# A graph layer's edge sort: the first chunk's places packed without padding, and a third of the second sort's tile operands made on ScalarE as steps in two further PSUM banks

**Trace summary.** How to read it: one execution, slowest core, us unless ns; L and a number is a source line. 1 busy time by engine, 2 the same in 40 slices (tenths; PEclk the granted TensorE clock), 3 DMA queues, 4 the chain that set the end, 5 groups by cost and what they waited for, 6 DMA issues and landing times. The chain is left out here.

```text
span 1994.8 us, 27369 instructions
## 1 busy us (share of the span) xinstructions
PE 1523.0 (76%) x6558; PEld 884.5 (44%) x6558; DVE 1369.3 (69%) x3735; ACT 710.5 (36%) x1954; POOL 982.7 (49%) x969
## 2 busy tenths in 40 slices
PE   4699995668777776365565658887693999999997
PEld 2255542233333333033333325554482766666665
DVE  8999897889999998376666657666781433444344
ACT  4488890008788785000000002111281222222221
POOL 0000006777777777777777777777263111111111
PEclk7599997779999999565555558778555999999999
DMA  6980013333333333833333334444465122223200
GB/s 189 175 152 33 33 35 85 100 98 96 98 98 96 99 98 99 87 119 98 101 99 100 99 112 134 130 128 127 139 228 163 39 97 97 105 97 102 101 9 5
DMA packets 101501, 204.49 MB, mean 103 GB/s; under 512 B 19795, under 2 KB 64761, under 8 KB 99393
## 3 DMA queue, kind: packets, MB, share of 16 engines
q0 software_dynamic: 49488, 131.52, 23.7%
q1 hardware_dynamic: 43164, 64.16, 12.3%
q10 hardware_dynamic: 8700, 7.07, 1.3%
HBM read 157.43 MB, written 49.89 MB: 104 GB/s over the span
## 5 line engine op out<-in xcount | busy, mean ns | idle before, releaser
L511 POOL DMA_INDIRECT w<-xn_parts,idx x830 | 853.5, 1028 | 260.9 <-issue 234.0
L1018 DVE TENSOR_TENSOR XA<-XA,bank 128x257 f32 x878 | 367.7, 419 | 278.6 <-PE bank L765 248.6
L764 PE MATMUL bank<-w,S 128*128 (+1 forms) x878 | 292.5, 336 | 293.4 <-SPq L461 119.1
L764 PEld LDWEIGHTS bank<-w,S 128*128 128x128 f16 x878 | 92.5, 105 | 515.7 <-issue 301.3
L765 PE MATMUL bank<-w,S 128*128 (+1 forms) x878 | 296.9, 341 | 0.0
L1800 POOL DMA_INDIRECT out<-ob,tok x64 | 66.4, 1038 | 401.1 <-DVE ob L1786 384.8
L596 ACT ACTIVATE LV<-LH,v 125x128 f16<-125x128 f16 x600 | 182.1, 387 | 194.0 <-DVE LH L1268 193.7
L1724 PE MATMUL bank<-w,ht 128*117 128x256 f32 (+1 forms) x1024 | 223.7, 379 | 0.0
L1713 PE MATMUL bank<-xt,w 128*128 128x468 f32 (+1 forms) x512 | 214.7, 578 | 0.8 <-ACT xt L1738 0.8
L1748 ACT ACTIVATE ht<-bank,b1c 128x468 f32<-128x468 f32 (+1 forms) x128 | 85.7, 669 | 333.2 <-PE bank L1713 333.2
L1724 PEld LDWEIGHTS bank<-w,ht 128*117 128x117 f32 (+1 forms) x1024 | 188.8, 186 | 30.5 <-issue 0.4
(11 more groups left out here) (290 smaller groups left out, 2330.9 us busy)
## 6 DMA issues: line engine op xcount, KB each, us to landing
w<-f SPq DMA_DIRECT2D x16, 1024.0 KB, 7.6
w<-xn_parts,idx POOLq DMA_INDIRECT x830, 2.8
expert_rows<-XA SPq DMA_DIRECT2D x2, 6296.5 KB, 64.2
xb<-expert_rows SPq DMA_DIRECT2D x8, 1028.0 KB, 11.2
xb<-expert_rows SPq DMA_DIRECT2D x8, 939.7 KB
XA<-x SPq DMA_DIRECT2D x6, 1024.0 KB, 5.6
xn_parts<-w POOLq DMA_DIRECT2D x12, 512.0 KB, 3.4
work<-x ACTq DMA_DIRECT2D x48, 128.0 KB, 2.3
```

The source lines that it names most:

```text
L511: pool.indirect_dma_start(ring[:, o:o + 2 * D], None, tab, bass.IndirectOffsetOnAxis(ap=idx[:, t:t + 1], axis=0)).then_inc(s_g[t % RING], 16)
L764: pe.matmul(psA[t % AR][:, 0:AGW], lhs, ring_high[:, ds(o, AGW)], start=True, stop=True)
L1018: v.tensor_tensor(XA[:, ds(o, AGW)], XA[:, ds(o, AGW)], psA[t % AR][:, 0:AGW], ALU.add).then_inc(s_ev, 1)
```

**Timings so far.**

| | before |
|---|---|
| time, median of 3 (lowest to highest) | 1993.53 us (1993.17 to 1998.12) |
| profiled execution: its own time, its span | 1996.49 us, 1994.8 us |
| busy: TensorE, VectorE, ScalarE, GpSimd | 1523.0, 1369.3, 710.5, 982.7 us |
| gathers (L511), count and mean on GpSimd | 830, 1028 ns |
| first and last gather start | 305.8, 1410.9 us |
| additions to XA (L1018), count and mean | 878, 419 ns |
| first sort: value copies on ScalarE start | 95.0 to 300.3 us |
| second sort: value copies on ScalarE start (L596) | 451.2 to 786.2 us |

**Task.**

```python
# x: (6250, 256); 100000 edges (src, dst), both drawn from 0..6249
xn = layernorm(x)
agg = segment_sum(xn[dst], src, 6250); cnt = segment_sum(1, src, 6250)   # edge_index = (src, dst): src is summed into
gnn = xn @ W1.T + b1 + (agg / max(cnt, 1)) @ W2.T + b2
k, v = per_head_layernorm(xn, kln), per_head_layernorm(xn, vln)          # 8 heads of 32
mix = xn @ (k.T @ v / 6250 per head) + xn
x = x + gnn + mix
x = x + experts(layernorm(x))     # top 1 of 8 experts, 256 -> 1024 -> 256, capacity 977 rows each
```

**Modification.** Chunk 0's places are dense too: 344 tiles in 392 items, with the place step, the turning and picking of sources and the ring's bookkeeping that chunk 1 had. In the second sort, every third column's tile operand is made by ScalarE as sign(n - tile - 0.5), a step; TensorE sums these columns in two banks of their own, and the decode takes the difference of neighbouring places and adds half of it to the other banks' sums. The operations of TensorE for a column stay two products. The plan's costs and its end are set anew.

```diff
-    for cols, padded in ((352, True), (448, False)):
-        tiles = (cols * EP + NB * (P - 1)) // P if padded else -(-cols * EP // P)
+    for cols in (352, 448):
+        tiles = -(-cols * EP // P)
...
 VEVERY = 4
+STEP_EVERY = 3
 
 COLS0, COLS1 = CHUNKS[0][1], CHUNKS[1][1]
-T0 = CHUNKS[0][3]
-DENSE = -(-COLS1 * EP // P)
-ITEMS = DENSE + NB - 1
-IW = -(-ITEMS // SB) * SB
+DENSE = tuple(-(-c[1] * EP // P) for c in CHUNKS)
+ITEMS = tuple(n + NB - 1 for n in DENSE)
+IW = tuple(-(-n // SB) * SB for n in ITEMS)
+T0, G0 = ITEMS[0], DENSE[0]
 AHEAD = 16
 WMAX = max(c[1] for c in CHUNKS)
-TMAX = max(T0, IW)
+TMAX = max(IW)
...
-    costs = [430] * NB + [3500, 7000, 4000] + [1100] * (NB + RB1) + [700] * 5 + ([1070] + [350] * (LB - 1)) * (COLS1 // LB) + [1300] * REST + [3000]
+    costs = [430] * NB + [3500, 7000, 4000] + [1100] * (NB + RB1) + [700] * 5 + [
+        (720 if k % LB == 0 else 0) + (20 if by_steps(k) else 350) for k in range(COLS1)] + [1300] * REST + [3000]
...
-        while k < len(costs) and spent < total * (t + 1) // (T0 - RING):
+        while k < len(costs) and spent < total * (t + 1) // (T0 - GR - SB):
...
     @block.sync
+        def landed(u):
+
+            sp.wait_ge(s_g[u % RING], 16 * (u // RING + 1))
             sp.sem_inc(s_land, 1)
-            u = t - T0 - AHEAD
-            if 0 <= u < DENSE - RING:
-                if u % GR == 0:
-                    last[:] = nc.values_load_multi_w_load_instructions(
-                        tile_used[:, u:u + GR], engines=[mybir.EngineType.SP], min_val=T0 + 1, max_val=T0 + ITEMS,
-                        skip_runtime_bounds_check_because="a tile is in no more than NB items, the place step counts them")[1]
-                sp.wait_ge(s_tile, last[u % GR] & 1023)
-                sp.sem_inc(s_free, 1)
+
+        def let_go(u):
+
+            c = u >= G0
+            i = u - c * G0
+            if i == 0:
+                sp.wait_ge(s_rows, c + 1)
+            if i % GR == 0:
+                many = min(GR, DENSE[c] - i)
+                last[:] = nc.values_load_multi_w_load_instructions(
+                    tile_used[c][:, i:i + many], engines=[mybir.EngineType.SP], min_val=1, max_val=sum(ITEMS),
+                    skip_runtime_bounds_check_because="a tile is in no more than NB items, the place step counts them")[1]
+            sp.wait_ge(s_tile, last[i % GR] & 1023)
+            sp.sem_inc(s_free, 1)
+
+        for u in range(sum(DENSE)):
+            if u == G0:
+                sp.wait_ge(s_dec, 2)
+                for n, row in enumerate((vw, vb)):
+                    sp.dma_start(hrow[:, n * D:(n + 1) * D],
+                                 row.rearrange("h a c -> a (h c)").partition_broadcast(P)).then_inc(s_late, 16)
+                sp.dma_start(b2r[:, :], gb2.rearrange("(a n) -> a n", a=1).partition_broadcast(P)).then_inc(s_late, 16)
+            landed(u)
+            if AHEAD <= u < sum(DENSE) - RING + AHEAD:
+                let_go(u - AHEAD)
...
-        for t in range(T0 + DENSE):
-            if t in (0, T0):
-                pool.wait_ge(s_dec, 1 if t == 0 else 2)
-            if t >= RING and t % 2 == 0:
-                if t < T0 + RING:
-                    pool.wait_ge(s_tile, t + 2 - RING)
-                else:
-                    pool.wait_ge(s_free, t - T0 + 2 - RING)
-            o = slot(t)
+        for u in range(sum(DENSE)):
+            if u in (0, G0):
+                pool.wait_ge(s_dec, 1 if u == 0 else 2)
+            if u >= RING and u % 2 == 0:
+                pool.wait_ge(s_free, u + 2 - RING)
+            o = slot(u)
             pool.indirect_dma_start(ring[:, o:o + 2 * D], None, tab,
-                                    bass.IndirectOffsetOnAxis(ap=idx[:, t:t + 1], axis=0)).then_inc(s_g[t % RING], 16)
+                                    bass.IndirectOffsetOnAxis(ap=idx[:, u:u + 1], axis=0)).then_inc(s_g[u % RING], 16)
...
     @block.scalar
         for k in range(COLS1):
             if k % CW == 0:
                 act.wait_ge(s_lh, COLS0 + k + CW)
+            if by_steps(k):
+                act.activation(tile_slot(k), iota_t[0:EP, 0:CHUNKS[1][3]], ACT.Sign, bias=step_bias[:, k:k + 1])
             for n, v in enumerate((v1, v2)):
                 ins = act.activation(value_slot(k, n), lane_slots(k, 1), ACT.Copy, scale=v[0:EP, COLS0 + k:COLS0 + k + 1])
             ins.then_inc(s_lv, 1)
...
     @block.tensor
+        def dense_starts(c, pq):
+            pe.wait_ge(s_mc, c + 1)
+            pe.matmul(pq[0:SROWS, 0:2], ends[0:NB, :], mc16[0:NB, 0:2], start=True, stop=True).then_inc(s_ec, 1)
+
+        def dense_items(c, pp, pq):
+
+            w, tiles = IW[c], CHUNKS[c][3]
+            pe.wait_ge(s_ge, c + 1)
+            pe.matmul(psG[0][:, 0:w], ones16[0:NB, 0:1].to_broadcast([NB, P]), from_first[0:NB, 0:w], start=True, stop=True)
+            pe.matmul(psG[1][:, 0:w], rest16[0:NB, 0:1].to_broadcast([NB, P]), at_first[0:NB, 0:w], start=True, stop=True)
+            pe.matmul(pq[:, 0:w], rest16[0:NB, 1:2].to_broadcast([NB, P]), at_last[0:NB, 0:w], start=True, stop=True)
+            pe.matmul(pp[0:1, 0:tiles], ones16[0:NB, 0:1], from_start[0:NB, 0:tiles],
                       start=True, stop=True).then_inc(s_bk, 1)
 
-        def dense_turn():
-
...
         def clear(c):
-            for n in range(2):
-                pe.matmul(psS[c][n][:, 0:CHUNKS[c][3]], zero16[0:EP, :], iota_t[0:EP, 0:CHUNKS[c][3]], start=True, stop=False,
+            for n in range(2 + 2 * c):
+                pe.matmul((psS[c][n] if n < 2 else psT[n - 2])[:, 0:CHUNKS[c][3]], zero16[0:EP, :], iota_t[0:EP, 0:CHUNKS[c][3]], start=True, stop=False,
                           skip_group_check=True)
...
         def column1(k):
             for n in range(2):
-                ins = pe.matmul(psV[n][:, 0:CHUNKS[1][3]], value_slot(k, n), tile_slot(k), start=False, stop=False,
+                out = psT[n] if by_steps(k) else psV[n]
+                ins = pe.matmul(out[:, 0:CHUNKS[1][3]], value_slot(k, n), tile_slot(k), start=False, stop=False,
                                 skip_group_check=True)
             ins.then_inc(s_col, 1)
...
         def sum_tile(t):
             if t == 0:
                 pe.wait_ge(s_one, 2)
-            if t < T0:
-                o = slot(t)
-                pe.wait_ge(s_g[t % RING], 16 * (t // RING + 1))
-            else:
-                i = t - T0
-                if i % GR == 0:
-                    many = min(GR, ITEMS - i)
-                    item[:] = [nc.values_load_multi_w_load_instructions(
-                        row[:, i:i + many], engines=[mybir.EngineType.PE], min_val=low, max_val=high,
-                        skip_runtime_bounds_check_because="an item's tile is one of the DENSE tiles, its slot one of the ring")[1]
-                        for row, low, high in ((item_slot, 0, (RING - 1) * GW), (item_need, 1, DENSE))]
-                o = item[0][i % GR]
-                pe.wait_ge(s_land, item[1][i % GR] & 511)
+            c = t >= T0
+            i = t - c * T0
+            if i == 0:
+                pe.wait_ge(s_rows, c + 1)
+            if i % GR == 0:
+                many = min(GR, ITEMS[c] - i)
+                item[:] = [nc.values_load_multi_w_load_instructions(
+                    row[:, i:i + many], engines=[mybir.EngineType.PE], min_val=low, max_val=high,
+                    skip_runtime_bounds_check_because="an item's tile is one of its chunk's tiles, its slot one of the ring")[1]
+                    for row, low, high in ((item_slot[c], 0, (RING - 1) * GW), (item_need[c], 1, sum(DENSE)))]
+            o = item[0][i % GR]
+            pe.wait_ge(s_land, item[1][i % GR] & 1023)
...
         close(0)
+        dense_turn(0)
+        dense_pick(0)
...
-                pe.wait_ge(s_ht, col + 1)
+                pe.wait_ge(s_ht, col + 1 - (k + 1) // STEP_EVERY)
                 column1(k)
...
     @block.vector
+        def place_dense(c, pp, pq):
+
+            (_, cols, _, tiles), w, t0, R = CHUNKS[c], IW[c], c * T0, SROWS
+            v.wait_ge(s_mu, (2 * c + 1) * NB)
             step(v.tensor_tensor_scan(summed[0:R, 0:cols], onesw[0:R, 0:cols], pp[0:R, 0:cols], 0.0, ALU.mult, ALU.add))
             wait()
...
+        def decode_dense(c, gap):
+
+            (_, _, u0, tiles), w, t0 = CHUNKS[c], IW[c], c * T0
             v.wait_ge(s_sx, c + 1)
+            tiles = DENSE[c]
             a, b, d, e = (DI[:, n * TMAX:n * TMAX + tiles] for n in range(4))
-            v.tensor_copy(a, psS[c][0][:, 0:tiles])
-            step(v.tensor_copy(b, psS[c][1][:, 0:tiles]))
+            if c == 0:
+                v.tensor_copy(a, psS[c][0][:, 0:tiles])
+                step(v.tensor_copy(b, psS[c][1][:, 0:tiles]))
+            else:
+                for n, o in enumerate((d, e)):
+                    step(v.tensor_copy(o.bitcast(F32), psT[n][:, 0:tiles]))
+                wait()
+                for n, o in enumerate((d, e)):
```

(157 more changed lines are left out.)

50 lines of the change are left out of this document (2 added, 48 removed).

**Forecast.** Gathers pace the stretch ahead of the second sort, then ScalarE the sort (about 365 us), so the second chunk's gathers start near 821 instead of 838 us: 17 to 20 us saved, 1974 us, range 1945 to 1993.

**Outcome.** Slower: a run takes 1.5% more time than it did.

The changed kernel takes 2028.03 us (median of 8 runs, 2019.63 to 2033.03). Its ratio to the kernel before is 1.0147, with a 95% interval of 1.0125 to 1.0168: it is slower by about 29 us. (Timed again beside it, the kernel before took 1997.9 us, the median of 8 runs.) The profiled execution has a span of 2031.6 us, against 1994.8 before.

A forecast was written before the change was run, and what follows sets the result against it.

The forecast's parts named there:

- the stretch ahead of the second sort: Before the second sort: stays gather-paced at 142 us, with 122 products on 107 gathers, so the sort starts near 447 us.
- The gathers: GpSimd, first chunk: 48 gathers fewer (392 to 344) would be 65 us at 1.36 us each, not expected to be collected.
- ScalarE's time in the second sort: Second sort: 149 tile operands move to ScalarE at 0.55 us after overlap, 82 us more, so ScalarE needs 353 us.
- some idle: Second sort: idle on ScalarE takes its 353 us to about 365 us, so the sort ends near 812 us.
- The first sort: First sort: products narrow from 392 to 344 columns, for which 10 us of gain was allowed.
- The longer place step and decode: Before the first sum: a cost of 5 to 6 us, set against the first sort's gain.
- The second chunk: Second chunk's gathers and everything behind them: unchanged, only starting earlier, near 821 us instead of 838.
- The sum: Whole kernel: second chunk's gathers start near 821 instead of 838 us, about 17 to 20 us saved, giving 1974 us.
- the named risks: Other outcomes: ring waits, near 2002 us; a step of only about 0.4 us, about 1950; gathers as only bound, near 1925.
- ScalarE kept waiting by the ring of column slots: Second sort: twelve slots keep ScalarE waiting a tenth, sort 395 us, kernel near 2002 us; chance of slower overall 0.12.

The follow-up runs named there:

- the dense chunk alone: Changed kernel with its dense first chunk, but all 448 tile operands of the second sort on VectorE, no second bank pair, old plan costs: ratio 0.9964, 1993.96 us.
- the steps alone: Kernel before, padded first chunk (392 gathers), plus only the steps on ScalarE, their two banks and the plan's new costs: ratio 0.9995, 2000.00 us.

**Why the prediction was wrong.**

The forecast was 1974 us, 1% faster; measured were 2028 us, 1.47% slower. Its mechanism was half of the truth: it said that the second sort would come to be paced by ScalarE and would swallow most of what 48 gathers less bring. Two steps failed: the price of a dense item on TensorE's queue stood in the sum at nothing, and the stretch ahead of the second sort was kept at 142 us as gather-paced, where it took 170.4 us.

**Main cause.** Making the first chunk dense puts two loads of 16 registers, 1.10 us each, into TensorE's in-order queue ahead of every sixteen items (112 loads in the kernel, 62 before). In the second sort that stops products and columns for about 2.1 us, fifteen times. With the two values packed into one register, and so one load instead of two, the second sort took 348.0 us instead of 366.7 and the kernel 1.0019 of the time before (2001.33 us) instead of 1.0147.

Neither half of the change loses alone: the dense chunk alone took 0.9964 of the time before, the steps alone 0.9995. That isn't because one makes the other worse in the sort. The last item of the second sort comes 38.5 us later with the dense chunk alone, 31.2 us later with the steps alone and 67.6 us later with both, nearly the sum. But the kernel before had 48.3 us between that item and the second chunk's first gather, and either delay alone fits into them; both together don't, and that gather comes 32.8 us later.

For TensorE's queue the Trainium skill ("TensorE: Matmul & The Clock Gate", "The mechanism") says that matmuls start and end in strict order. The trace agrees: behind the pair of loads at 792.1 and 793.3 us, the products of a column whose values were ready at 793.2 us start at 795.0 us, after those of the item ahead of it in the program (794.8 us). What a register load does to this queue is shown by the trace alone: no product starts from 792.4 to 794.7 us.

**The gathers.** The forecast said that 392 to 344 gathers would be worth 65 us if they were the only bound, and that this would not be collected; the second was right, the first no run tested. After the change GpSimd waits 106 us in the second sort for free slots of the ring of gathered tiles, and the second chunk's gathers start not behind the first's but 13.5 us behind the last item of the sort. In the kernel before 48.3 us lay between the two, time in which a slower sort cost nothing; with the steps alone the sort's end moved by 31 us and the time not at all. The dense chunk uses up that cover.

**ScalarE's time in the second sort.** Forecast: 0.63 us for a step, 0.55 after overlap, 353 us in all, 365 us for the sort. Measured: 0.647 us for a step, 343 to 347 us in all, 366.7 us for the sort. The 365 is near by luck: ScalarE's own time is 6 to 10 us less than forecast, and what the sort takes above it is about 20 us, not the 12 us that I allowed as "some idle" with no cause. Most of it is the register loads; with half of them the sort took 348.0 us, 6 us over ScalarE's 341.6 us. The Trainium skill ("ScalarE: Activation LUTs", "What ACT_TABLE_LOAD costs") gives an ACTIVATE with a pointer operand about 280 ns plus 0.833 ns per element. The rows agree: 387 ns at 128 columns, 647 at 440.

**The stretch ahead of the second sort.** This step failed outright. The forecast kept it at 142 us, as gather-paced: 122 items on 107 gathers. It took 170.4 us, because items pace it and not gathers. An item took 1.40 us, hardly more than the 1.38 us of before, but there are 122 and not 102 of them, and the gathers' lead over the items grew to nearly 30 tiles (7 before). How many items lie ahead of the sort is set by the plan, which spreads the sort over the first chunk's items by estimated costs. With its costs as in the kernel before, 104 items ahead of the sort at 1.45 us, the stretch took 150.5 us, and the kernel 1.0099 of the time before. So the plan's new costs, which count a step as 20 and shorten the sort's share of the items although ScalarE's time can't shrink, are a second, smaller cause. It is worth about 10 us, but the intervals of the two ratios touch (1.0065 to 1.0134 and 1.0125 to 1.0168). Here the loads weigh less: with one load the 122 items still took 165.6 us. What else paces items there, where VectorE is busy 128 of 170 us and TensorE waits for its masks, was not taken apart.

**The first sort.** The forecast allowed 10 us from narrower products. The stretch from its first to its last ScalarE copy went from 205.3 to 203.0 us. TensorE was relieved (56.4 to 54.1 of 60 us), but ScalarE, whose copies don't depend on the number of tiles, was at 54 of 60 us and stayed there. That I took the fullest of three nearly full engines for the only bound is my reading; no run tested it. The longer place step and decode were forecast at 5 to 6 us and cost 8.8: the first copy starts 6.4 us later, and from the last copy to the first item it takes 2.4 us more. So the sums began 6.5 us later than before, 11 us later than forecast.

**The second chunk.** It was taken as unchanged. Its gathers took 584.5 us instead of 577.1, and 577.2 with one load instead of two. But the kernel before has the same two loads per sixteen items there and took 577.1 us, so this doesn't say what made it longer. All four runs with a dense first chunk and two loads took 581 to 586 us, both with a padded one 579 to 580; the 7 us stay open.

**The sum.** The forecast put the second chunk's first gather at 821 us, and the saving at 838 less 821. But 838 is the end of a window that already holds 396 gathers, four more than the first chunk has; in the kernel before that gather starts at 833.8 us. So 821 us meant 12.8 us saved and not 17 to 20. From the profiled execution before, 1996.5 us, this gives 1983.7 us. To it come the first item 11 us later than forecast, the stretch ahead of the sort 28 us longer, the sort 2 us, its end to the first gather 13.5 us instead of 9, the second chunk 7 us, and off it 3.5 us behind the last gather: 2033, where the profiled execution took 2033.2 us. With one load instead of two the kernel still took 2001 us and not 1974. So the second load alone is about 25 us of the miss; the rest is mostly the stretch ahead of the sort (165.6 us there) and the first sort. Of the named risks, the one that came nearest in time, ScalarE kept waiting by the ring of column slots in a sort of 395 us, was not what happened.

**What to carry to other kernels.**

When a change turns static addresses into ones read from a table, count the register loads on the in-order queue of each engine that takes them: here 2.2 us per sixteen items on TensorE, and packing two values into one register won about 25 us back. Before taking work off one resource, find how long it has covered for the others: the padded chunk's gathers hid 48 us between the sort's end and the next chunk, and two changes that delayed that end by 38.5 and 31.2 us, and were free or gained alone, lost 1.5% together. Where three engines are nearly equally full (56.4, 54.5 and 54.2 of 60 us in the first sort), relieving one may buy little: 2.3 us of 205 here, where 10 had been allowed. And a plan that interleaves work by estimated costs must count the costs of the engine that will pace it.

**What the runs showed of the hardware.**

A load of 16 registers from SBUF took TensorE's queue 1.10 us (median 1105 ns in the traces of the kernel before, the changed kernel and the one with one load), and two of them came one after the other with 60 ns between. The Trainium skill ("DMA: Bandwidth & Descriptors", "Latency and other measured facts") names a floor of about 600 ns for such a load; the trace comes close: its shortest took 588 ns, at the end of the dense first chunk, where only eight registers are loaded. The time isn't in proportion to the number of registers, since the loads of the last six items took 825 to 831 ns.

The loads also go with a lower granted clock in the second sort: 0.94 in the changed kernel, 0.92 with the dense chunk alone, 0.98 with one load instead of two, 0.99 with the steps alone in a padded chunk. In the changed kernel's sort the clock fell from 2.4 to 1.2 GHz behind ten of the fifteen pairs of loads, and TensorE spent 46 of 367 us at the lower level; with single loads it fell behind one of fifteen, and the sort had 11 us at that level. Around a pair, 440 columns took 0.35 us before the gap and up to 0.57 us within 1 us after it. So the loads cost by the gap and by the slower columns behind it, and how much of the 18.7 us between two loads and one is the clock's was not separated.
